# Late logits behind the transposes, and an earlier slot for the turned attention rows, in a graph layer with nucleus attention

## The chip, the cores and the metric

The kernel runs on one core of a Trainium2 chip. TensorE (PE) multiplies and transposes, VectorE (DVE), ScalarE (ACT) and GpSimd (POOL) compute, and SyncE (SP) issues most of the DMA. The metric is the device time of one execution in microseconds (us). Three runs of the kernel before gave 2368.61, 2365.89 and 2368.04 us.

## What is computed

There are N = 3327 nodes with 256 features and a dense 0/1 adjacency matrix. A first graph layer is followed by a second one of two steps. One step of the second layer is, cut to what matters:

```
Q, K   = Xa @ W1, Xa @ W3
logits = Q @ W2 @ K.T                       # 3327 x 3327
keep   = the largest of each row until their softmax mass reaches 0.9
A      = softmax(logits where keep, else -inf)
Xf, Xb, Xa = Rf @ Xf, Rb @ Xb, A @ Xa       # Rf, Rb: scaled adjacency
Z      = Z + Xf @ U1[s] + Xb @ U2[s] + Xa @ U3[s]
```

After the two steps come a residual and a layer norm. The sort of the reference is replaced in the kernel by a search for a cut on the exponentials of each row.

## The kernel before

Rows are padded to 26 tiles of 128. The second layer is an outer loop over its two steps (s = 0 and s = 1 in the code, "the first step" and "the second step" here) and in each a loop over 26 row tiles, so there are 52 passes. All orders are written out by hand: each engine has its own program, and the engines wait for each other by semaphores alone. There is no scheduler.

A pass t of the loop does, per engine:

- PE (`step` in the tensor block): `logits(t + 2, LOGITS_EARLY)`, the first two of four column chunks of the logits two tiles ahead. Then it waits for `probs_ready` of tile t and turns the kept probabilities of tile t (`window`, 26 blocks of 128 columns) in seven groups of up to four into the two PSUM banks `flip_ps`, group g in bank g % 2, line 818. Before group g (from 2 on) it waits until ACT has copied group g - 2 to `probs_t`. Between the groups stand the two late chunks of logits(t + 2): chunk 2 after group 2, chunk 3 after group 4 (`LATE_AFTER`). Then come A @ Xa (line 827, "the product"), four transposes of the diffused rows (line 833) and `diffuse`: 26 blocks with two matmuls each (line 804), for tile t + 1. Inside `diffuse`, before block number `KEPT_AT` = 20, `turn_kept` turns the attention rows `ht` of tile t (line 792). After it come the next queries and keys (line 749, first step only) and the products with U (lines 844 to 850).
- DVE (`step` in the vector block): the cut search on the exponentials (two passes over the row at line 1065), the ranking of the largest (lines 1195 to 1218), the kept probabilities (line 1246, in the second step line 1238 too), then `kept_inv` (line 1372), which raises `probs_ready`. Right after it DVE copies the two early logit chunks of tile t + 2 out of PSUM (line 1050). The two late chunks of tile t + 2 are copied in the next pass: in the first step after the search has evaluated one cut (a pass at line 1065 stands ahead of them), in the second step before that, with some small operations ahead only. After the late chunks DVE raises `logits_copied`.
- ACT: copies each turned group to `probs_t` (line 637), then waits for `logits_copied`, makes the exponentials of tile t + 2 (line 584) and evaluates trial cuts (lines 601 and 603). Only behind those stands the copy of the product to `ht` (line 646), for which `turn_kept` waits on PE. Behind `turn_kept` ACT copies the turned rows (lines 655 and 656), for which line 749 waits.

The logit chunks pass through two PSUM tensors `lg`: chunks 0 and 2 through one, 1 and 3 through the other. Three chunks have 512 columns a half, the last has 128. A turned group is complete for ACT when its last transpose is done. The last two tiles of each step have no tile t + 2, so their passes turn the 26 blocks with no logits in between.

Of the kernel before, what the change touches and what calls it, by code (L numbers as in the profile page):

```python
# [46 lines left out]
TAKE = 3.0e38  # L47
MARGIN = 10.0
TRIES = 4.0
KEPT_AT = 20  # L50
LATE_AFTER = (2, 4)
OVER = 1.000001

HALVES = ((0, NT // 2), (NT // 2, NT))
# [6 lines left out]
LOGITS_LATE = list(range(min(2, NL), NL))  # L61
# [11 lines left out]
def graph_layers(nc, x, adj, w0, b0, w1, w2, w3, u1, u2, u3, gamma, beta, out):  # L73
    ctx = ExitStack()
    with ctx:
# [248 lines left out]
        def tiles_loop(eng, body):  # L324


            with eng.Fori(0, NT // 2 - 1) as i:
                for b in range(2):
                    body(i * 2 + b, i, b)
            for b in range(2):  # L330
                body(NT - 2 + b, NT // 2 - 1, b)

        def tile_of(m, b):
            return m + HALF_T * b
# [12 lines left out]
        def is_last(t):  # L347
            return isinstance(t, int) and t == NT - 1

        def tile3(buf, t):  # L350

            return buf[:, t, :] if isinstance(t, int) else buf[:, bass.ds(t, 1), :].rearrange("p a d -> p (a d)")
# [328 lines left out]
        def _(pe):  # L681
# [64 lines left out]
            def query_key(b):  # L746

                for c in range(DC):
                    last = T.matmul(flip_ps[0][:, 0:P], flat(wqk[:, c, 1 - b:3 - b, :]), xt[:, c, :], start=(c == 0), stop=(c == DC - 1))
                last.then_inc(qk_step, 1)  # L750
# [24 lines left out]
            for s in range(2):  # L775
                r0, r1 = DA * s, DA * (s + 1)

                def logits(t, b, uses, chunks):
                    pe.wait_ge(q_in[s][b], DMA * 2 * uses)
                    for c in chunks:  # L780
                        c0, w = LOGIT_CHUNKS[c]
                        pe.wait_ge(logits_used[s], t * NL + c + 1)
                        for h in range(2):
                            last = T.matmul(lg[c % 2][:, h * CHUNK:h * CHUNK + w], q_tile[b][DA * h:DA * (h + 1), :],  # L784
                                            k_all[DA * h:DA * (h + 1), s, c0:c0 + w], start=True, stop=True)
                        last.then_inc(logits_ready[s], 1)

                def turn_kept(t, b):

                    pe.wait_ge(xa_ready[s], t + 3)  # L790
                    for c in range(DC):
                        last = T.transpose(pv_ps[:, D + c * P:D + (c + 1) * P], ht[b][:, c * P:(c + 1) * P], ident[:, :])
                    last.then_inc(x_turned[s], 1)

                def diffuse(t, b, uses, kept=None):

                    pe.wait_ge(s_in[s][b], DMA * uses)
                    pe.wait_ge(fb_ready[s], t + 1)
                    width, src = (D, parts) if s == 0 else (2 * D, both)
                    for k in range(NT):  # L800
                        if kept is not None and k == KEPT_AT:
                            turn_kept(*kept)
                        for part in range(2):
                            last = T.matmul(s_ps[:, 0:width], s_tile[b][:, k, :], src[:, k, part, :],  # L804
                                            start=(k == 0 and part == 0), stop=(k == NT - 1 and part == 1))
                    last.then_inc(s_done[s], 1)

                def step(t, m, b):
                    more = not (isinstance(t, int) and t >= NT - 2)
                    if more:  # L810
                        logits(t + 2, b, m + 2, LOGITS_EARLY)

                    pe.wait_ge(probs_ready[s], t + 1)
                    for g, (k0, n) in enumerate(P_GROUPS):
                        if g >= 2:
                            pe.wait_ge(p_moved[s], t * NG + g - 1)
                        for k in range(n):
                            last = T.transpose(flip_ps[g % 2][:, k * P:(k + 1) * P],  # L818
                                               window[:, (k0 + k) * P:(k0 + k + 1) * P], ident[:, :])
                        last.then_inc(p_flipped[s], 1)  # L820
                        if more and g in LATE_AFTER:
                            logits(t + 2, b, m + 2, [LOGITS_LATE[LATE_AFTER.index(g)]])

                    pe.wait_ge(y_out[s], t + 1)
                    pe.wait_ge(p_moved[s], (t + 1) * NG)
                    for k in range(NT):
                        last = T.matmul(pv_ps[:, 0:D], probs_t[:, k * P:(k + 1) * P], xcur[:, k, :], start=(k == 0),  # L827
                                        stop=(k == NT - 1))
                    last.then_inc(pv_done[s], 1)

                    pe.wait_ge(fb_ready[s], t + 2)
                    for c in range(2 * DC):
                        last = T.transpose(flip_ps[1][:, c * P:(c + 1) * P], xfb[:, c * P:(c + 1) * P], ident[:, :])
                    last.then_inc(fb_turned[s], 1)
                    if is_last(t):
                        turn_kept(t, b)
                    else:
                        diffuse(t + 1, 1 - b, m + 1 + b, kept=(t, b))
                    pe.wait_ge(x_t_ready[s], t + 1)
                    if s == 0:  # L840
                        query_key(b)

                    if s == 0:
                        T.matmul(pv_ps[:, 0:D], ident[:, :], tile3(xcur, tile_of(m, b)), start=True, stop=False)
                    else:
                        pe.wait_ge(y_loaded[1], DMA * (t + 1))
                        T.matmul(pv_ps[:, 0:D], ident[:, :], y_in[:, :], start=True, stop=False)
                    for j, turned_part in enumerate((xfbt[:, 0:DC, :], xfbt[:, DC:2 * DC, :], xt[:, :, :])):
                        for c in range(DC):
                            last = T.matmul(pv_ps[:, 0:D], turned_part[:, c, :], u_sb[:, j, c, :], start=False,  # L850
                                            stop=(j == 2 and c == DC - 1))
                    last.then_inc(y_done[s], 1)
                    if s == 0:
                        pe.wait_ge(qk_out, t + 2)
                if s == 1:
                    pe.wait_ge(xa_in, DMA)
                    pe.wait_ge(lo_ready[0], NT + 1)
                pe.wait_ge(u_in[s], DMA * 3)
                pe.wait_ge(k_mean, s + 1)
                for t in range(2):  # L860
                    logits(t, t, 1, LOGITS_EARLY + LOGITS_LATE)
                diffuse(0, 0, 1)
                tiles_loop(pe, step)

        @block.vector
# [568 lines left out]
```

## Time and profile before

| what | value |
|---|---|
| median of three runs | 2368.04 us |
| the profiled execution | 2368.61 us |
| its span, first to last instruction | 2366.9 us |
| PE busy (matmul) | 1934.3 us, 82% |
| DVE busy | 1722.1 us, 73% |
| ACT busy | 1219.0 us, 52% |
| granted clock of PE, mean | 0.939 |

The shares are means over parts with different limits: the adjacency and the first layer end near 440 us, the first step of the second layer runs from there to about 1300 us, the second step to about 2300 us. The page's matmul times are pipelined, so the ends of neighbours overlap. The profiled time is 0.6 us above the median.

### The profile page before, as it was taken

The page shows a single profiled execution, that of the slowest core. Times are in us where ns is not written, and L with a number is a line of the kernel's source. Part 1 is how long each engine was busy: PE and PEld are TensorE (multiplying, and loading weights), DVE is VectorE, ACT ScalarE, POOL GpSimd, SP SyncE. Part 2 cuts the span into 40 slices and gives each one's busy share as a digit, 9 for nine tenths or more (in the row PEclk, how much of TensorE's full clock was granted, in tenths as well). Part 3 has the DMA queues.
Part 4 walks back from the last instruction along what each step waited for, and adds up shares of the span by engine and source line. Part 5 has one row for each costly group of instructions (what it writes and reads, how often), then busy time and mean ns, then how long its engine had stood idle before and what let it go on. Part 6 is the DMA issues. An engine that isn't in the chain of part 4 may idle for free.

```text
span 2366.9 us, 38368 instructions
## 1 busy us (share of the span) xinstructions
PE 1934.3 (82%) x12364; PEld 1437.2 (61%) x12364; DVE 1722.1 (73%) x4419; ACT 1219.0 (52%) x1886; POOL 68.1 (3%) x115
## 2 busy tenths in 40 slices
PE   0888884469999999999567469999898999999980
PEld 0777773257777777777456146656566566665660
DVE  5111116288888888888884388898888988888857
ACT  1111113456666666666332557667576675666720
POOL 0000002100000000000000000000000000000000
PEclk9999997689999999999789689999999999999995
DMA  4555550211111111111010210110100101001003
GB/s 109 134 144 143 143 131 35 83 37 41 41 41 41 41 41 41 41 41 41 21 39 12 88 36 18 35 35 18 35 24 30 35 18 35 32 21 35 17 20 120
DMA packets 59226, 123.87 MB, mean 52 GB/s; under 512 B 13491, under 2 KB 45617, under 8 KB 58928
## 3 DMA queue, kind: packets, MB, share of 16 engines
q1 hardware_dynamic: 45872, 93.58, 11.6%
q0 software_dynamic: 3744, 22.14, 5.3%
q10 hardware_dynamic: 9568, 7.67, 1.0%
q8 instruction: 16, 0.26, 0.0%
q14 instruction: 26, 0.21, 0.0%
HBM read 107.99 MB, written 37.49 MB: 61 GB/s over the span
## 4 chain that ended last, share of the span: by engine, by line
PE 44%; DVE 31%; DVEq 12%; issue 7%; ACT 3%; DMA 2%; SPq 0%; ACTq 0%
PE bank L827 13%; PE bank L731 7%; PE bank L804 6%; DVE stats L1195 5%; PE bank L818 5%; DVE window L1065 5%; PE lg L784 4%; DVE scraps L1065 4%; DVEq L1370 3%; PE bank L850 3%; DVEq L1242 2%; DVE window L1238 2%; DVE s_tile L941 2%; DVE sorted_e L1204 1%; PE bank L705 1%
## 5 line engine op out<-in xcount | busy, mean ns | idle before, releaser
L827 PE MATMUL bank<-xcur,probs_t 128*128 128x256 f32 x2704 | 597.4, 381 | 37.9 <-ACT probs_t L637 37.9
L827 PEld LDWEIGHTS bank<-xcur,probs_t 128*128 128x128 f32 x2704 | 509.5, 190 | 117.5 <-ACT probs_t L637 47.1
L637 ACT ACTIVATE probs_t<-bank 128x512 f32<-128x512 f32 (+1 forms) x364 | 190.7, 565 | 310.4 <-PE bank L818 310.3
L818 PE MATMUL bank<-ident,window 128*128 128x128 f32 x1352 | 208.5, 298 | 151.7 <-DVE kept_inv L1372 139.9
L818 PEld LDWEIGHTS bank<-ident,window 128*128 128x128 f32 x1352 | 157.1, 150 | 253.7 <-DVE kept_inv L1372 163.4
L804 PE MATMUL bank<-both,s_tile 128*128 128x512 f16 x1352 | 300.1, 379 | 0.0
L1050 DVE TENSOR_SCALAR_CACHE_REDUCE expo<-lg 128x1024 f32 (+1 forms) x208 | 205.1, 1022 | 82.1 <-PE lg L784 65.9
L603 ACT ACTIVATE turned<-expo,found 128x3327 uint8<-128x3327 f32 x78 | 239.6, 3071 | 5.4
L601 ACT ACTIVATE turned<-expo,found 128x3327 uint8<-128x3327 f32 x78 | 239.3, 3068 | 3.7
L584 ACT ACTIVATE expo<-expo,neg_max 128x3327 f32<-128x3327 f32 x52 | 159.7, 3070 | 155.4 <-DVE neg_max L1059 155.4
L784 PE MATMUL lg<-k_t,q_tile 64*128 64x512 f32 (+1 forms) x832 | 202.2, 588 | 45.1 <-DMA q_tile<-q_scratch 23.8
L1195 DVE MAX8 stats<-window 128x8 f32<-128x208 f32 (+1 forms) x780 | 238.8, 383 | 0.0
L804 PEld LDWEIGHTS bank<-both,s_tile 128*128 128x128 bf16 x1352 | 132.3, 98 | 148.0
L1065 DVE SCALAR_TENSOR_TENSOR window<-expo,mine 128x3327 f32 (+1 forms) x54 | 198.9, 3684 | 5.6 <-issue 4.1
L1065 DVE SCALAR_TENSOR_TENSOR scraps<-expo,mine 128x3327 uint8 (+1 forms) x52 | 191.4, 3681 | 0.0
L731 PE MATMUL bank<-parts,s_tile 128*128 128x256 f16 x1352 | 170.9, 272 | 17.4 <-DVE s_tile L941 17.4
L804 PE MATMUL bank<-parts,s_tile 128*128 128x256 f16 x1352 | 155.9, 273 | 0.0
L850 PE MATMUL bank<-u_sb,turned 128*128 128x256 f32 x624 | 143.2, 379 | 0.0
L784 PEld LDWEIGHTS lg<-k_t,q_tile 64*128 64x128 f32 x832 | 72.4, 199 | 114.6 <-issue 85.0
L804 PEld LDWEIGHTS bank<-parts,s_tile 128*128 128x128 bf16 x1352 | 132.2, 98 | 14.8
L943 DVE TENSOR_TENSOR s_tile<-s_tile,q_stage 128x128 bf16 (+1 forms) x26 | 5.9, 226 | 176.5 <-PE bank L733 176.5
L850 PEld LDWEIGHTS bank<-u_sb,turned 128*128 128x128 f32 x624 | 118.6, 190 | 16.1
(226 smaller groups left out, 2179.9 us busy)
## 6 DMA issues: line engine op xcount, KB each, us to landing
s_tile<-s_scratch SPq DMA_DIRECT2D x52, 832.0 KB, 4.6
s_scratch<-s_tile SPq DMA_DIRECT2D x26, 832.0 KB, 3.4
expo<-in_adj POOLq DMA_DIRECT2D x25, 831.8 KB, 7.1
x_scratch<-both SPq DMA_DIRECT2D x1, 3328.0 KB, 9.5
q_tile<-q_scratch SPq DMA_DIRECT2D x104, 32.0 KB, 3.3
xa_scratch<-ht ACTq DMA_DIRECT2D x26, 128.0 KB, 1.7
y_scratch<-y_tile ACTq DMA_DIRECT2D x26, 128.0 KB, 1.7
xcur<-xa_scratch SPq DMA_DIRECT2D x1, 3328.0 KB, 12.2
```

The source lines that it names most:

```text
L601: A.activation(unused, expo[b][:, 0:N], ACT.Sign, scale=-1.0, bias=tried[b][r], accum_out=signs[:, :])
L603: A.activation(unused, expo[b][:, 0:N], ACT.Relu, scale=-1.0, bias=tried[b][r], accum_out=lack[:, :])
L637: A.activation(probs_t[:, k0 * P:(k0 + n) * P], flip_ps[g % 2][:, 0:n * P], ACT.Copy).then_inc(p_moved[s], 1)
L731: T.matmul(s_ps[:, 0:D], s_tile[b][:, k, :], parts[:, k, part, :], start=(k == 0 and part == 0), stop=(k == NT - 1 and part == 1), skip_gr ...
L784: last = T.matmul(lg[c % 2][:, h * CHUNK:h * CHUNK + w], q_tile[b][DA * h:DA * (h + 1), :], k_all[DA * h:DA * (h + 1), s, c0:c0 + w], star ...
L804: last = T.matmul(s_ps[:, 0:width], s_tile[b][:, k, :], src[:, k, part, :], start=(k == 0 and part == 0), stop=(k == NT - 1 and part == 1))
L818: last = T.transpose(flip_ps[g % 2][:, k * P:(k + 1) * P], window[:, (k0 + k) * P:(k0 + k + 1) * P], ident[:, :])
L827: last = T.matmul(pv_ps[:, 0:D], probs_t[:, k * P:(k + 1) * P], xcur[:, k, :], start=(k == 0), stop=(k == NT - 1))
L850: last = T.matmul(pv_ps[:, 0:D], turned_part[:, c, :], u_sb[:, j, c, :], start=False, stop=(j == 2 and c == DC - 1))
L1050: V.tensor_scalar(exps_of_halves(b, c0, c0 + w), lg[c % 2][:, :].rearrange("p (h n) -> p h n", h=2)[:, :, 0:w], 1.0, None, ALU.mult, ALU.m ...
L1065: V.scalar_tensor_tensor(out=out, in0=exps(b, 0, N), scalar=cut, in1=exps(b, 0, N), op0=ALU.is_lt, op1=ALU.mult, accum_out=under[:, :])
L1195: V.max(out=best[:, w * 8:(w + 1) * 8], in_=window[:, w * way:(w + 1) * way])
```

## The change

The two late logit chunks are no longer put between the transposes: both are issued after the seventh group and ahead of the product. `KEPT_AT` goes from 20 to 18, so that two blocks (four matmuls) of `diffuse` that stood ahead of `turn_kept` stand behind it. Nothing is added or taken away, and no other engine's program changes. Since one line of constants is gone, line numbers of the changed kernel are lower by one.

```diff
-KEPT_AT = 20
-LATE_AFTER = (2, 4)
+KEPT_AT = 18
...
                         last.then_inc(p_flipped[s], 1)
-                        if more and g in LATE_AFTER:
-                            logits(t + 2, b, m + 2, [LOGITS_LATE[LATE_AFTER.index(g)]])
+                    if more:
+                        logits(t + 2, b, m + 2, LOGITS_LATE)
```

This is PE's order in a pass of the first step before, from the last early chunk to the product. `lg` is a logit chunk and `bank<-ident,window` are turned groups; the REGISTER_ALU and ISA rows are addresses and waits.

```order
272 L784 MATMUL lg<-k_t,q_tile 128x512 x2
274 L818 MATMUL bank<-ident,window 128x128 x8
276 L818 MATMUL bank<-ident,window 128x128 x4
278 L784 MATMUL lg<-k_t,q_tile 128x512 x2
280 L818 MATMUL bank<-ident,window 128x128 x4
282 L818 MATMUL bank<-ident,window 128x128 x4
284 L784 MATMUL lg<-k_t,q_tile 128x128 x2
286 L818 MATMUL bank<-ident,window 128x128 x4
288 L818 MATMUL bank<-ident,window 128x128 x2
290 L827 MATMUL bank<-xcur,probs_t 128x256 x26
```

And this is the same place in the changed kernel. The passes of the second step are changed in the same way.

```order
272 L783 MATMUL lg<-k_t,q_tile 128x512 x2
274 L817 MATMUL bank<-ident,window 128x128 x8
276 L817 MATMUL bank<-ident,window 128x128 x4
278 L817 MATMUL bank<-ident,window 128x128 x4
280 L817 MATMUL bank<-ident,window 128x128 x4
282 L817 MATMUL bank<-ident,window 128x128 x4
284 L817 MATMUL bank<-ident,window 128x128 x2
286 L783 MATMUL lg<-k_t,q_tile 128x512 x2
288 L783 MATMUL lg<-k_t,q_tile 128x128 x2
290 L826 MATMUL bank<-xcur,probs_t 128x256 x26
```

Chunk 2 moved behind fourteen transposes that it stood ahead of, chunk 3 behind six. The second place is `diffuse` of the first step, on PE, before; `bank<-ident,ht` is `turn_kept`, and `turned,wqk` are the next queries and keys.

```order
293 L804 MATMUL bank<-parts,s_tile 128x256 x40
295 L792 MATMUL bank<-ident,ht 128x128 x2
296 L804 MATMUL bank<-parts,s_tile 128x256 x12
297 L749 MATMUL bank<-turned,wqk 128x128 x2
```

In the changed kernel the same place on PE reads so:

```order
293 L803 MATMUL bank<-parts,s_tile 128x256 x36
295 L791 MATMUL bank<-ident,ht 128x128 x2
296 L803 MATMUL bank<-parts,s_tile 128x256 x16
297 L748 MATMUL bank<-turned,wqk 128x128 x2
```

Four matmuls moved from ahead of `turn_kept` to behind it.

## Rows read from the trace of the kernel before

**Rows 1.** The page, part 4: the chain that ended last, by engine.

```profile
PE 44%; DVE 31%; DVEq 12%; issue 7%; ACT 3%; DMA 2%; SPq 0%; ACTq 0%
```

**Rows 2.** Waits, 500 to 1100 us: who waited for whom, total us, times, longest.

```profile
DVE expo L1050 <- PE lg L784: 31.5, 20, 3.2
```

**Rows 3.** Waits, 1340 to 2240 us.

```profile
PE bank L818 <- DVE kept_inv L1372: 67.8, 24, 26.6
DVE expo L1050 <- PE lg L784: 1.0, 2, 0.7
```

**Rows 4.** Timeline, first step: start, us, engine, line, work [idle before, releaser].

```profile
931.39 1.99 PE L784 MATMUL lg<-k_t,q_tile 64*128 64x512 f32 x8
932.57 1.22 DVE L1050 TENSOR_SCALAR_CACHE_REDUCE expo<-lg 128x1024 f32 x1 [1.42 <-PE lg L784]
933.31 1.09 PE L818 MATMUL bank<-ident,window 128*128 128x128 f32 x8
934.01 1.08 ACT L637 ACTIVATE probs_t<-bank 128x512 f32<-128x512 f32 x2 [2.12 <-PE bank L818]
934.66 0.66 PE L818 MATMUL bank<-ident,window 128*128 128x128 f32 x4 [0.25 <-ACT probs_t L637]
935.24 1.13 PE L784 MATMUL lg<-k_t,q_tile 64*128 64x512 f32 x4
936.30 1.09 PE L818 MATMUL bank<-ident,window 128*128 128x128 f32 x8
937.33 0.49 PE L784 MATMUL lg<-k_t,q_tile 64*128 64x128 f32 x4
937.75 0.87 PE L818 MATMUL bank<-ident,window 128*128 128x128 f32 x6
938.44 0.87 ACT L637 ACTIVATE probs_t<-bank 128x512 f32<-128x512 f32 x2 [0.36 <-PE bank L818]
939.37 11.49 PE L827 MATMUL bank<-xcur,probs_t 128*128 128x256 f32 x52 [0.74 <-ACT probs_t L637]
940.40 1.23 DVE L1050 TENSOR_SCALAR_CACHE_REDUCE expo<-lg 128x1024 f32 x1 [0.34 <-issue]
```

**Rows 5.** Timeline, first step, around the turning of ht.

```profile
925.57 0.47 ACT L646 ACTIVATE ht<-bank,kept_inv 128x256 f32<-128x256 f32 x1 [0.23 <-issue]
926.30 0.38 PE L792 MATMUL bank<-ident,ht 128*128 128x128 f32 x2
926.41 1.30 PEld L804 LDWEIGHTS bank<-parts,s_tile 128*128 128x128 bf16 x12
927.27 0.38 ACT L656 ACTIVATE turned<-bank 128x256 f32<-128x256 f32 x1
```

**Rows 6.** Timeline, second step, a pass at full clock.

```profile
1560.86 1.09 PE L818 MATMUL bank<-ident,window 128*128 128x128 f32 x8 [2.26 <-DVE kept_inv L1372]
1562.79 1.13 PE L784 MATMUL lg<-k_t,q_tile 64*128 64x512 f32 x4
1566.03 1.23 DVE L1050 TENSOR_SCALAR_CACHE_REDUCE expo<-lg 128x1024 f32 x1 [0.34 <-issue]
```

**Rows 7.** Timeline, second step, a slowed pass, the one behind it, and the step's first.

```profile
1451.02 2.73 PE L818 MATMUL bank<-ident,window 128*128 128x128 f32 x12 [2.24 <-DVE kept_inv L1372]
1487.63 1.09 PE L818 MATMUL bank<-ident,window 128*128 128x128 f32 x8 [1.04 <-DVE kept_inv L1372]
1379.87 2.08 PE L784 MATMUL lg<-k_t,q_tile 64*128 64x512 f32 x4
```

**Rows 8.** Timeline, last pass of the first step: no logits among the transposes.

```profile
1276.04 1.09 ACT L637 ACTIVATE probs_t<-bank 128x512 f32<-128x512 f32 x2 [0.42 <-PE bank L818]
1279.38 0.44 PE L818 MATMUL bank<-ident,window 128*128 128x128 f32 x2 [0.20 <-ACT probs_t L637]
```

**Rows 9.** Timeline, last but one pass of the second step: no logits either.

```profile
2255.85 1.10 PE L818 MATMUL bank<-ident,window 128*128 128x128 f32 x8 [3.73 <-DVE kept_inv L1372]
2260.80 0.20 PEld L818 LDWEIGHTS bank<-ident,window 128*128 128x128 f32 x2 [0.37 <-ACT probs_t L637]
```

## The prediction

> **What bounds the kernel now.** I read the chain of work that ended last first: PE holds 44% of it, DVE and its sequencer 43% [rows 1]. That is two different bounds, and the waits of each step tell them apart. In the first step DVE waits for the early logits of PE in every pass, 31.5 us in 20 passes [rows 2]: PE sets the pace. In the second step DVE waits for PE's logits twice, for 1.0 us in all, and PE waits for DVE's `kept_inv` in all 24 passes [rows 3]: DVE sets the pace, and anything that makes DVE wait there lengthens the pass by the same amount. Then I read one pass of each step in the timeline. I call F the start of a pass's first transposes.
>
> **The late chunks, first step.** Before, the product starts 6.06 us after F (933.31 to 939.37) [rows 4]. The transposes without logits can be read in the pass that has none: from ACT's first copy to PE's last group 3.34 us (1276.04 to 1279.38) [rows 8]. ACT's first copy starts at F + 0.70 [rows 4], so the last group comes at F + 4.04. Four transposes take 0.58 us until the next work starts (934.66 to 935.24), so two take 0.29: chunk 2 starts at F + 4.33. It lasts 1.13 us and lets the next work start after 1.06; chunk 3 lets it start after 0.42 (937.33 to 937.75) [rows 4]. So chunk 2 is complete at F + 5.46, before at F + 3.06, and the product starts at F + 4.33 + 1.06 + 0.42 = F + 5.81, 0.25 us earlier. ACT's last copy is over by then. The gain is the idle time of PE between the groups, most of which the chunks had already filled. DVE takes chunk 2 at 940.40, which is F + 7.09, so here the later chunk is covered by DVE's own pass over the row.
>
> **turn_kept, first step.** Is the product's 0.25 us kept? PE turns `ht` at 926.30, and ACT has it ready at 925.57 + 0.47 = 926.04 [rows 5]. A handover from ACT to PE takes 0.06 us (938.44 + 0.87 = 939.31 to 939.37 [rows 4]), so the earliest start is 926.10. ACT's side of this doesn't move: `ht` stands behind the exponentials and the trial cuts, and they start from DVE's late copies, which follow in a fixed row from the early logits at the start of the pass. So only 0.20 of the 0.25 us could be had even with KEPT_AT = 20. With 18 PE arrives four matmuls earlier, at 0.109 us each (1.30 us of weight loads for 12 [rows 5]), that is 0.44 us: at 926.30 - 0.25 - 0.44 = 925.61. It waits until 926.10, and then has sixteen matmuls left rather than twelve. The pass becomes 0.44 - 0.20 = 0.24 us longer. What the earlier turning could save is a wait behind it, and there is little: ACT's copies end at 927.65, and the twelve weight loads end at 927.71 [rows 5]. In the 20 steady passes (those of [rows 2]) this is 4.8 us. The first pass and the one behind a repeated search start at the low clock, and their `ht` is ready long before; the earlier product gives some 0.5 us in each. Sum of the first step: 4 us slower. Bounds: -5 us (20 x -0.25, if `ht` didn't bind) and +9 us (20 x 0.44, if the product came no earlier).
>
> **The late chunks, second step.** DVE has only small operations ahead of the late copies here. It takes chunk 2 at 1566.03, which is F + 5.17, and it didn't wait for it: the chunk starts at 1562.79 and is complete at F + 3.06 [rows 6]. That is a slack of 2.1 us. The change moves the end of chunk 2 by 2.40 us, to F + 5.46. With a handover from PE to DVE of 0.05 us (931.39 + 1.13 = 932.52 to 932.57 [rows 4]) DVE starts at F + 5.51. It waits, and everything of DVE behind it is late by 0.34 us. Chunk 3 is ready by then. Queued behind the waiting copy on DVE are the rest of the cut search, the ranking and the next `kept_inv`, for which PE waits; ACT's exponentials wait for the copy too, with time to spare. So in a pass at full clock the cost is 0.34 us. `KEPT_AT` costs and gives nothing here, as PE has time.
>
> **The same in slowed passes.** Ahead of F PE idles in this step, and in some passes the granted clock is at its lower level, 1.2 GHz, in the transposes: at 1451.02 twelve last 2.73 us [rows 7], where eight and four at 2.4 GHz are done 2.0 us after F. Of the 15 passes of this view whose idle time ahead is 2.2 us, 7 are slowed; of the 8 with at most 1.2 us, none, and 1487.63 is the one behind the slowed pass shown [rows 7]. The chain copy, transposes, copy, transposes gets longer then, and chunk 2 now stands at its end. The trace has such a pass without logits: the last group comes at 2260.80, F + 4.95 [rows 9]. Add 0.4 for it and 1.13 for the chunk at the high clock or 2.08 at the low one (1379.87 [rows 7]): chunk 2 is complete between F + 6.5 and F + 7.4, and DVE is late by 1.4 to 2.3 us. I take 1.5, near the lower end, since the slowed passes of before are at the high clock again by the time of chunk 3. Idle time ahead of F becomes 2.26 + 0.34 + 0.25 = 2.85 us at full clock, and 1.04 + 1.5 = 2.5 us behind a slowed pass, so the 8 safe passes are safe no longer. At the old rate of 7 in 15, 11 of 23 passes would be slowed; with more idle time I take 13. That is 13 x 1.5 + 10 x 0.34 = 22.9 us, and 2 us for the first pass of the step, which starts behind a long wait. Bounds: 24 x 0.34 = 8 us (never slowed) and 24 x 2.3 = 55 us (always, up to chunk 2).
>
> Here a page argues against the change. The Trainium skill, "TensorE: Matmul & The Clock Gate", section "A second HAM failure mode: psum-queue depth-cycling", says that work that goes round a few PSUM banks with small idle gaps between its groups makes the clock swing between its two levels. The 26 transposes round two banks are this pattern, and of the two passes shown that have them unbroken one ran at 2.4 GHz [rows 8] and one lost it on the way [rows 9], so the trace agrees in part.
>
> **Sum.** Against the profiled execution's own 2368.6 us (span 2366.9 and 1.7 around it, 0.6 above the median): 4 + 2 + 22.9 = 29, so 2397 us.
>
> **Rivals.**
> - The clock stays up. DVE waits only 0.34 us a pass, 8 us, plus 4 to 5: 2381 us. For it: 16 of 24 passes were at full clock. Against it: more idle time ahead of every pass.
> - The clock is low in every pass of the second step through chunk 2: 55 + 4, 2427 us. For it: the pass of [rows 9] lost its clock after eight transposes. Against it: the one of [rows 8] didn't, and the slowed passes of before had recovered within some 4 us.
> - DVE doesn't wait: if the groups alone pass faster than 3.34 us and chunk 2 is ready by F + 5.1, the second step costs nothing, and the first step's +4 and -5 leave 2366 to 2372 us. It needs 0.34 us; the row of the groups alone is a measured one in this very kernel.
> - Faster: the first step takes the 0.25 us of each product, because `ht` comes earlier than I think, and the second step gives nothing back: 20 x 0.25 plus 1, 2363 us. It decides where `ht` is ready by 925.6, 0.4 us before its row. Nothing in the profile speaks for it but that PE's transposes no longer stop for logits.
>
> **How the numbers follow.** About 0.2% (4.7 us) either way can't be told from no change. Forecast, DVE late in both kinds of pass, 2385 to 2411 us: 0.67. Clock stays up, 2378 to 2385: 0.14. Always low, above 2411: 0.07. DVE doesn't wait, within 0.2%: 0.07. Faster: 0.05. Slower is therefore 0.88, same 0.07, faster 0.05. The range 2378 to 2412 us takes in the forecast and the first rival and leaves out the rest, some 0.19.
>
> **What would show it.** In the changed profile the first group of waits should have DVE's late copy (now line 1049) waiting for PE's logits in nearly all passes of the second step, some 25 us in total, where it was 1.0 us. The second step's passes should take 36.9 us at full clock and about 38.1 us slowed, before 36.6 (1451.02 to 1487.63 [rows 7]); more of them should begin with slow transposes. In the first step the product should start 5.8 us after F, PE should wait for ACT's `ht` ahead of line 791, and a steady pass should be 0.24 us longer. The prediction is wrong if DVE's copy in the second step still follows its own work, or if line 791 waits and the pass is no longer all the same.

## The result, and the profile after

The changed kernel takes 2405.86 us (median of four runs, 2404.57 to 2407.76), the kernel before 2366.97 us in the same comparison: a ratio of 1.0165, 95% interval 1.0147 to 1.0182. That is 39 us slower, where 29 were forecast. The profiled execution took 2408.84 us with a span of 2406.6 us, before 2368.61 and 2366.9.

The waits of the two steps in the changed kernel, first 500 to 1105 us, then 1340 to 2290 us (who waited for whom, total us, times, longest us). Every line number of the changed kernel is one lower than before.

```profile
DVE expo L1049 <- PE lg L783: 35.0, 20, 1.9
...
PE bank L817 <- DVE kept_inv L1371: 100.3, 24, 26.6
DVE expo L1049 <- PE lg L783: 46.5, 24, 2.5
```

The last line answers to the second of [rows 3], which was 1.0 us in two waits: DVE's copy of chunk 2 now waits in all 24 passes. Each of these waits has 0.34 us in it that the copy's own preparation took before too (the "issue" of [rows 6]), so 46.5 - 24 x 0.34 = 38.3 us are new, and that is the result to within 1 us. The second step grew by 38.2 us, from the first `kept_inv` to the last but one (878.8 us before, 917.1 us after). PE waits for DVE longer than before (100.3 us for 67.8) because it is through with its part while DVE is late. The page of the changed profile shows the shift of the bound, in its part 4:

```profile
DVE 34%; PE 31%; DVEq 13%; ACT 12%; issue 7%; DMA 2%; ACTq 1%; SPq 0%
```

Against [rows 1] PE has gone from 44% to 31% and ACT from 3% to 12%.

A pass of the second step in the changed kernel, from the timeline (start, us, engine, line, work, idle before):

```profile
1569.07 0.16 DVE L1371 RECIPROCAL kept_inv<-cells 128x1 f32 x1 [0.18 <-issue]
1569.29 4.66 PE L817 MATMUL bank<-ident,window 128*128 128x128 f32 x24 [3.22 <-DVE kept_inv L1371]
1574.16 0.44 PE L817 MATMUL bank<-ident,window 128*128 128x128 f32 x2 [0.22 <-ACT probs_t L636]
1574.53 1.35 PE L783 MATMUL lg<-k_t,q_tile 64*128 64x512 f32 x8
1575.89 1.23 DVE L1049 TENSOR_SCALAR_CACHE_REDUCE expo<-lg 128x1024 f32 x1 [1.75 <-PE lg L783]
```

F is 1569.29. PE sat idle for 3.22 us ahead of it (2.26 in [rows 6]). The first 24 transposes take 4.66 us; the mean granted clock from F to the end of the transposes is 0.68. Chunk 2 begins at F + 5.24, and DVE starts its copy at F + 6.60 rather than F + 5.17. All 24 passes of the step with late chunks have slow transposes, where 8 had them before. The mean granted clock of 1400 to 2240 us is 0.95, before 0.99. In every fifth pass (the fourth of the step, the ninth and so on) the low clock lasts through all, or all but one, of the 26 transposes:

```profile
1683.48 6.04 PE L817 MATMUL bank<-ident,window 128*128 128x128 f32 x26 [3.20 <-DVE kept_inv L1371]
```

Why it is every fifth isn't settled.

The same part in the first step, with the turning of `ht` (line 791) of that pass:

```profile
935.24 1.09 PE L817 MATMUL bank<-ident,window 128*128 128x128 f32 x8
936.58 1.15 PE L817 MATMUL bank<-ident,window 128*128 128x128 f32 x8 [0.25 <-ACT probs_t L636]
937.92 1.15 PE L817 MATMUL bank<-ident,window 128*128 128x128 f32 x8 [0.20 <-ACT probs_t L636]
939.27 0.44 PE L817 MATMUL bank<-ident,window 128*128 128x128 f32 x2 [0.19 <-ACT probs_t L636]
939.64 1.35 PE L783 MATMUL lg<-k_t,q_tile 64*128 64x512 f32 x8
942.33 1.23 DVE L1049 TENSOR_SCALAR_CACHE_REDUCE expo<-lg 128x1024 f32 x1 [0.34 <-issue]
...
956.61 0.47 ACT L645 ACTIVATE ht<-bank,kept_inv 128x256 f32<-128x256 f32 x1
957.14 0.20 PEld L791 LDWEIGHTS bank<-ident,ht 128*128 128x128 f32 x2 [0.65 <-ACT ht L645]
957.42 1.91 PE L803 MATMUL bank<-parts,s_tile 128*128 128x256 f16 x16
...
964.65 1.09 PE L817 MATMUL bank<-ident,window 128*128 128x128 f32 x8
```

Here the transposes are fast, though they are unbroken too. The product starts at F + 5.68 (940.92), DVE's copy doesn't wait, and PE waits 0.65 us for `ht`, as was said. The pass is 964.65 - 935.24 = 29.41 us long; it alternates with 29.49, and was 29.19 before.

### The profile page after: what moved, and what is told of

Its sections match the earlier page's. It is cut to its first block, busy times and chain, and to the rows that moved or that the text cites. A ratio compares the mean times of both kernels' runs of the same rounds, so it can differ in the third digit from the quotient of the medians.

```text
span 2406.6 us, 38368 instructions
## 1 busy us (share of the span) xinstructions
PE 1959.0 (81%) x12364; PEld 1462.6 (61%) x12364; DVE 1722.7 (72%) x4419; ACT 1223.4 (51%) x1886; POOL 68.3 (3%) x115
## 4 chain that ended last, share of the span: by engine, by line
DVE 34%; PE 31%; DVEq 13%; ACT 12%; issue 7%; DMA 2%; ACTq 1%; SPq 0%
DVE scraps L1064 7%; PE bank L730 7%; PE bank L817 6%; DVE stats L1194 5%; DVE window L1064 4%; PE lg L783 4%; ACT turned L600 3%; ACT turned L602 3%; DVEq L1369 3%; PE bank L826 3%; ACT expo L583 3%; PE bank L849 3%; PE bank L803 3%; DVEq L1241 2%; DVE window L1237 2%
## 5 line engine op out<-in xcount | busy, mean ns | idle before, releaser
L817 PE MATMUL bank<-ident,window 128*128 128x128 f32 x1352 | 242.3, 337 | 193.4 <-DVE kept_inv L1371 172.7
L817 PEld LDWEIGHTS bank<-ident,window 128*128 128x128 f32 x1352 | 182.3, 170 | 281.4 <-DVE kept_inv L1371 196.5
L783 PE MATMUL lg<-k_t,q_tile 64*128 64x512 f32 (+1 forms) x832 | 181.8, 556 | 45.6 <-DMA q_tile<-q_scratch 23.8
```

Of the source, the lines that this page charges most:

```text
L817: last = T.transpose(flip_ps[g % 2][:, k * P:(k + 1) * P], window[:, (k0 + k) * P:(k0 + k + 1) * P], ident[:, :])
```

## The experiments

The changes are told against the kernel before, unless it says otherwise. All ratios are to the kernel before.

**One half of the change at a time.** `e1_late_only` is the changed kernel with `KEPT_AT` back at 20:

```diff
-KEPT_AT = 18
+KEPT_AT = 20
```

> Both late chunks behind the seventh group in both steps, KEPT_AT left at 20. Theory (each half of the change costs for itself: the chunk order through DVE's wait in the second step, KEPT_AT through PE's wait for ht in the first): the second step stays some 38 us longer than before, the first loses the 0.44 us of the four matmuls and becomes shorter than before by 0.14 us in 20 passes and by 3 us in the two passes that start at the low clock; 33 us above the kernel before, ratio 1.014. Rival (KEPT_AT shares in the second step's loss): the ratio falls clearly below 1.010.

It took 2400.46 us, ratio 1.0142 (1.0126 to 1.0157), 33 us slower than before, as forecast. `e2_kept_only` is the other half:

```diff
-KEPT_AT = 20
+KEPT_AT = 18
```

> KEPT_AT = 18 alone, the late chunks between the groups as before. Theory: PE reaches line 792 0.44 us earlier, waits for ACT's ht and has four more matmuls behind it; the steady pass of the first step is set by ht, as in the changed kernel, 29.44 us for 29.19, 20 times 0.25 is 5 us slower, ratio 1.002. The second step stays the same. Rival (turned rows that are ready sooner save a wait at line 749): up to 2 us faster, ratio 0.999.

It took 2370.15 us, ratio 1.0012 (1.0003 to 1.0021), about 3 us slower. Its steady pass is 29.40 and 29.49 us in turn, as in the changed kernel, which makes the 5 us of the forecast. The three passes of the first step that follow a long wait give 1.5 us back (31.23, 30.55 and 27.50 us for 31.53, 31.46 and 27.77). All of it lies ahead of the product, where they have fewer slow transposes than before (13, 12 and 22 for 16, 16 and 26), so it isn't `KEPT_AT` that gives it. The chunks' order alone costs 33 us; `KEPT_AT` costs 3 us alone and 5 us on top of the order (2405.86 to 2400.46).

**One step at a time.** `e3_first_step` has the late chunks at the end in the first step alone:

```diff
-                        if more and g in LATE_AFTER:
+                        if s == 1 and more and g in LATE_AFTER:
                             logits(t + 2, b, m + 2, [LOGITS_LATE[LATE_AFTER.index(g)]])
+                    if s == 0 and more:
+                        logits(t + 2, b, m + 2, LOGITS_LATE)
```

> Late chunks behind the seventh group in the first step only, as before in the second, KEPT_AT 20. Theory: product 0.37 us earlier in the first step, of which ht lets 0.14 us through in 20 passes, and some 3 us in the two passes that start at the low clock: 6 us faster than before, ratio 0.9976. Rival (what PE gains is lost in the wait for ht altogether): no difference, ratio 1.000.

It took 2360.83 us, ratio 0.9972 (0.9962 to 0.9982), 7 us faster than before, where 6 were forecast. `e4_second_step` has 0 and 1 exchanged in both conditions:

> Late chunks behind the seventh group in the second step only, as before in the first, KEPT_AT 20. Theory: the whole loss is here, DVE waits 1.4 to 2.2 us for chunk 2 in all 24 passes: 38 us slower than before, ratio 1.016. Rival (part of the loss is elsewhere): clearly less than 1.014.

It took 2405.87 us, ratio 1.0164 (1.0148 to 1.018), 38 us slower. In its second step DVE waits 46.5 us in 24 waits, to the digit as in the changed kernel. The same edit is worth -7 us in the step that PE bounds and +38 us in the step that DVE bounds. Together they make 32 us, and e1, which has it in both steps, measured 33.

**The order or the clock?** In `e5_after_fill8` the changed kernel's PE does eight matmuls of no use in the idle time of the second step. What they write is overwritten by the transposes.

```diff
+                    if s == 1 and more:
+                        for k in range(8):
+                            T.matmul(flip_ps[0][:, :], both[:, 0, 0, 0:P], both[:, 0, 0, :], start=True, stop=True)
+
                     pe.wait_ge(probs_ready[s], t + 1)
```

> The changed kernel with eight extra matmuls (512 columns, results overwritten) in the second step, in PE's idle time between the early logits and the wait for kept_inv: some 1.8 us of PE work a pass. Theory (most of the wait is the low clock that follows the 3.2 us of idle time): the transposes run at 2.4 GHz, chunk 2 is complete at F + 5.5, DVE waits 0.4 us a pass instead of 1.8, the pass takes 37.0 us for 38.1; 12 us above the kernel before, ratio 1.005, of which 2 us are the first pass. Rival (the order alone makes the wait, the clock does not matter): unchanged at 1.0165, or more.

It took 2382.88 us, ratio 1.0069 (1.0052 to 1.0085): 23 us faster than the changed kernel by doing more, and 16 us slower than before, where 12 were forecast. A pass of its second step, from the timeline:

```profile
1411.20 1.90 PE L814 MATMUL bank<-both 128*128 128x512 f16 x8
1414.48 1.09 PE L821 MATMUL bank<-ident,window 128*128 128x128 f32 x8 [1.38 <-DVE kept_inv L1375]
1418.52 0.44 PE L821 MATMUL bank<-ident,window 128*128 128x128 f32 x2 [0.20 <-ACT probs_t L636]
1418.88 1.35 PE L783 MATMUL lg<-k_t,q_tile 64*128 64x512 f32 x8
1420.24 1.23 DVE L1053 TENSOR_SCALAR_CACHE_REDUCE expo<-lg 128x1024 f32 x1 [0.92 <-PE lg L783]
```

With the extra matmuls only 1.38 us are idle ahead of F, and the transposes run at 2.4 GHz in all passes that have late chunks but the first. Chunk 2 starts at F + 4.40 for 5.24 above. The pass takes 37.18 us; with slow transposes it took 38.10, and before the change 36.61. So of the 1.49 us that a usual pass got longer, 0.57 belong to the order and 0.92 to the clock.

The order's part was forecast at 0.34 us. Two things make the difference. Chunk 2 starts at F + 4.40 rather than 4.33, and the copy starts 0.23 us after the chunk's end (1418.88 + 1.13 = 1420.01, then 1420.24) rather than 0.05. The second comes from the form of the wait. In the loop DVE's program has the late copy's wait as an instruction of its own, ahead of the copy; in the passes written out behind the loop the copy carries it. From the instruction order of DVE, in the loop and behind it:

```
628 L1049 ISA [waits logits_ready_1]
629 L1049 TENSOR_SCALAR expo,maxes<-lg 128x2x512
...
812 L1049 TENSOR_SCALAR expo,maxes<-lg 128x2x512 [waits logits_ready_1]
```

And so the changed kernel's last pass with late chunks, which is behind the loop, has the short handover (2262.83 + 1.13 = 2263.96, then 2264.01):

```profile
2262.83 1.35 PE L783 MATMUL lg<-k_t,q_tile 64*128 64x512 f32 x8
2264.01 1.23 DVE L1049 TENSOR_SCALAR_CACHE_REDUCE expo<-lg 128x1024 f32<-128x1024 f32 x1 [2.00 <-PE lg L783]
```

A late copy in the loop of another run, that of chunk 3 in `e8_chunk3_late` below, has the long handover too (1756.73 + 0.49 = 1757.22, then 1757.41). That it is the form of the wait is read from these two kinds of passes; no run changed the form alone.

`e6_before_fill8` puts the same eight matmuls into the kernel before.

> The kernel before with the same eight extra matmuls in the second step. Theory: the passes no longer start slowed, but DVE did not wait for chunk 2 in those either, so the time stays: ratio 1.000 within 0.002. Rival (the low clock cost something before too): faster by up to 8 us, ratio 0.997. If PE's spare time is too short for them: slower.

It took 2367.62 us, ratio 1.0002 (0.9992 to 1.0011). The 23 passes behind the first all run their transposes at full clock, most of them behind 0.4 us of idle time, and nothing is gained. One of them starts so in its timeline:

```profile
1596.67 1.09 PE L822 MATMUL bank<-ident,window 128*128 128x128 f32 x8 [0.38 <-DVE kept_inv L1376]
```

So the seven slowed passes behind the first of the step were free in the kernel before: chunk 2 had 2.1 us of slack, and slow transposes took less than that. The first pass is slow in e6 too, and there DVE waits for chunk 3, 0.66 us before and 0.40 us in e6.

**How much idle time slows a pass?** `e7_after_fill4` is e5 with four extra matmuls in place of eight.

> The changed kernel with four extra matmuls, some 0.9 us, so that about 2.3 us of idle time are left ahead of the transposes, as before the change. Theory (the share of slowed passes follows from the idle time): about half of the passes are slowed, some 25 us above the kernel before, ratio 1.010. Rival (any gap between the groups, not the idle time ahead, lowers the clock): all passes slowed, ratio 1.016.

It took 2391.17 us, ratio 1.0105 (1.0088 to 1.0122), 24 us slower than before, where 25 were forecast. Two passes that follow each other in its timeline:

```profile
1564.61 1.09 PE L821 MATMUL bank<-ident,window 128*128 128x128 f32 x8 [2.24 <-DVE kept_inv L1375]
1570.36 1.22 DVE L1053 TENSOR_SCALAR_CACHE_REDUCE expo<-lg 128x1024 f32 x1 [0.92 <-PE lg L783]
1601.78 5.39 PE L821 MATMUL bank<-ident,window 128*128 128x128 f32 x26 [2.21 <-DVE kept_inv L1375]
1608.45 1.23 DVE L1053 TENSOR_SCALAR_CACHE_REDUCE expo<-lg 128x1024 f32 x1 [1.84 <-PE lg L783]
```

Both have 2.2 us of idle time ahead. In the first DVE copies at F + 5.75, in the second the 26 transposes take 5.39 us for the 4.47 at full clock (the mean granted clock over them is 0.70), and DVE copies at F + 6.67. Of the 23 passes behind the first, 10 are slowed, all with this idle time. Before the change it was 7 of 15.

**Which chunk?** `e8_chunk3_late` leaves chunk 2 in its place.

```diff
-LATE_AFTER = (2, 4)
+LATE_AFTER = (2, 6)
```

> Chunk 2 behind the third group as before, chunk 3 alone behind the seventh, both steps, KEPT_AT 20. Theory (it is chunk 2 that DVE waits for): chunk 3 is wanted only 1.15 us after chunk 2 is, at F + 6.3, and is complete at F + 5.7 at full clock and at F + 7 in a slowed pass: 0 to 8 us slower than before, ratio 1.000 to 1.003. Rival (either chunk at the end costs the same): ratio above 1.010.

It took 2382.71 us, ratio 1.0070 (1.0053 to 1.0087), 16 us slower: between the two theories, and outside both. A usual pass of its second step:

```profile
1750.13 1.09 PE L818 MATMUL bank<-ident,window 128*128 128x128 f32 x8 [1.87 <-DVE kept_inv L1372]
1752.52 2.08 PE L784 MATMUL lg<-k_t,q_tile 64*128 64x512 f32 x4
1755.30 1.23 DVE L1050 TENSOR_SCALAR_CACHE_REDUCE expo<-lg 128x1024 f32 x1 [0.34 <-issue]
1756.73 0.49 PE L784 MATMUL lg<-k_t,q_tile 64*128 64x128 f32 x4
1757.41 0.42 DVE L1050 TENSOR_SCALAR_CACHE_REDUCE expo<-lg 128x256 f32 x1 [0.87 <-PE lg L784]
```

The copy of chunk 2 starts at F + 5.17 and doesn't wait, as forecast. The copy of chunk 3 waits 0.87 us. The mechanism is the one of the theory, chunk 3 complete only at F + 7.1 in a slowed pass; the miss is in the number of such passes, 20 of 24 and not 8. They had less idle time ahead than before, 1.87 us, and lost the clock only after the first eight transposes. Seventeen in a row were slowed, the last fifteen at 37.53 to 37.58 us each; then at 2050.54 one kept the clock behind the same 1.87 us of idle time, and of the five that follow two were slowed. So the share of slowed passes is no function of the idle time alone: 17 of 19 behind 1.9 us here, 7 of 15 behind 2.2 us before the change. Why the row of slowed passes broke isn't settled.

**Can the gain of e3 be raised?** In e3 PE still waits for `ht`. From the timeline of `e3_first_step`:

```profile
660.96 0.47 ACT L646 ACTIVATE ht<-bank,kept_inv 128x256 f32<-128x256 f32 x1
661.49 0.20 PEld L792 LDWEIGHTS bank<-ident,ht 128*128 128x128 f32 x2 [0.20 <-ACT ht L646]
662.58 0.38 ACT L656 ACTIVATE turned<-bank 128x256 f32<-128x256 f32 x1
663.01 0.52 PEld L749 LDWEIGHTS bank<-turned,wqk 128*128 128x128 f32 x4
```

`e9_first_kept21` sets `KEPT_AT = 21` in it, `e10_kept21_only` in the kernel before.

> As e3_first_step (late chunks behind the seventh group in the first step only), with KEPT_AT = 21. In e3 PE waits 0.20 to 0.30 us for ht ahead of line 792, and has 12 matmuls behind it. Theory: PE comes 0.22 us later, hardly waits, and has 10 matmuls behind it; ACT's copies of the turned rows take 1.35 us from there, so 0.1 us a pass is gained before line 749 waits for them: 2 us faster than e3, ratio to the kernel before 0.9965. Rival (line 749 waits for all that is gained): as e3, 0.9972.

> The kernel before with KEPT_AT = 21 alone. Theory: here the product comes 0.37 us later than in e3, so PE reaches line 792 at 22.30 us after F, 0.3 us behind ht, and line 749 then waits for ACT's copies: the pass gets 0.1 us longer or stays, 0 to 2 us slower, ratio 1.000 to 1.001. Rival (the sooner the rest of diffuse is done the better): 0.999.

e9 took 2360.66 us, ratio 0.9973 (0.9963 to 0.9984), no different from e3: the rival was right. The wait has only moved, to the line behind ACT's copies, which end at 661.42 + 0.38 = 661.80. From the timeline of e9:

```profile
661.42 0.38 ACT L656 ACTIVATE turned<-bank 128x256 f32<-128x256 f32 x1
661.85 0.52 PEld L749 LDWEIGHTS bank<-turned,wqk 128*128 128x128 f32 x4 [0.20 <-ACT turned L656]
```

e10 took 2370.50 us, ratio 1.0012 (1.0003 to 1.0021), 3 us slower, just above the 0 to 2 us of its theory: its steady pass is 29.33 us. So 20 is the best of 18, 20 and 21 in the kernel before. The chain from ACT's `ht` over PE's two transposes and ACT's two copies to line 749 is what binds the first step once the product is early enough, and with the product early (18 in the changed kernel, 20 in e3, 21 in e9) no other place of `turn_kept` was faster than 20.

## Why the prediction was right or wrong, point by point

The direction, the step in which the time is lost and DVE's wait for chunk 2 were right. The share of slowed passes was not, and it makes the 10 us between 29 and 39: 10 more passes at 1.5 us instead of 0.34 are 12 us. The smaller misses nearly cancel: the first step came out 3 us and the first pass of the second step 1 us below the sum, the slowed passes 3 us above it (1.62 us each on average). The state that came, every pass slowed, is the one of the rival "always low", to which the prediction gave 0.07. That the time still lies in the range, 6 us below its end, is in part luck: the rival's own price was too high.

- **What bounds each step: right.** e3 and e4 show it: the same edit has opposite signs in the two steps.
- **The product 0.25 us earlier in the first step: right, a little small.** It came 0.37 us earlier (F + 5.68). After the wide chunk 2 the narrow chunk 3 takes only 0.22 us more (1.35 for both together), where I added 0.42 from its old place among the transposes.
- **PE waits for `ht`, the pass gets 0.24 us longer: right.** It got 0.22 and 0.30 us longer in turn, 5.1 us over the steady passes. That `ht` is fixed against the start of the pass was right too: it is ready 21.9 us after F in both kernels.
- **The first step 4 us slower in all: mis-sized.** It came out at 1 us. The two passes at the low clock gained 1.3 us each, and the last two of the step 0.7 each, 3.9 together, where I had put 1. The last two have no late chunks; the first of them had 26 slow transposes before and 13 now, and for the other no cause is shown.
- **DVE late by 0.34 us at full clock: mis-sized.** It is 0.57 us, measured in e5, for the two reasons told there; in the changed kernel no pass was at full clock. I had taken the handover from the early copy, which has another form of wait.
- **1.4 to 2.3 us in a slowed pass, 1.5 taken: right, a little small.** 18 of the 23 later passes lost 1.4 to 1.5 us, four 2.1 to 2.2, the last 1.9; the first lost 1.0, where I had 2.
- **13 of 23 passes slowed: wrong.** It was all 23, and DVE's waits for the late chunks came to 46.5 us and not 25. The step that failed is the idle time: I set it to 2.85 us behind a fast pass and 2.5 us behind a slowed one. For the latter I kept the old start of the product in a slowed pass, F + 7.26. In the changed kernel the product of such a pass mostly starts at F + 6.6, so PE is done sooner while DVE is later, and the idle time is 2.24 + 1.49 - (6.60 - 6.05) = 3.18 us, the 3.2 us of the trace. Behind a fast pass it would have been the same, 2.24 + 0.57 + 0.37 = 3.18 us, as DVE's delay and the gain of the product were both forecast too small. e7 shows that the two kinds of pass leave the same idle time: 2.2 us behind both, after the extra matmuls. Behind 3.2 us all 23 passes were slowed. e5 shows the other end, where filled idle time keeps these passes fast, and e7 the mixture between.
- **The slowed passes were free before: not priced in the prediction, implied by the slack, and shown by e6** for all but the first of the step.

The rival in which the clock stays up would have given 2381 us, and e5 shows that state at 2383: it was a real alternative, and 1.8 us less of idle time on PE decide between the two (3.2 to 1.4). The rival in which every pass is low was right on the count, but not on the price (1.6 and not 2.3 us a pass).

The page that I weighed, the Trainium skill's "TensorE: Matmul & The Clock Gate", section "A second HAM failure mode: psum-queue depth-cycling", says that going round PSUM banks with small gaps lets the clock swing. The first step of the changed kernel has just this pattern in its 20 steady passes, with gaps of 0.2 us between the groups [the timeline of the first step above], and its mean granted clock from 560 to 1080 us is 1.00. There the trace doesn't agree; here the gaps inside the transposes did nothing by themselves, and every slowed pass of the second step had 1.9 us or more of idle time ahead of it.

## What to carry to other kernels

Before moving work that one engine makes for another, ask for the slack of the taker: here it was 2.1 us, the move took 2.4 even at full clock, and the overdraw came back in every pass. Where two stages share the code and differ in what bounds them, try the order in each alone; late chunks at the end in the first step only, as in e3, are 7 us faster than the kernel before and 45 us faster than the changed one. And when a wait lengthens the idle time of TensorE, look whether its clock falls behind it, and count that as part of the price: it was 0.92 of 1.49 us here, and matmuls of no use in the gap took it away.

## What the runs showed of the hardware

- In the second step the granted clock fell to its lower level in the transposes behind 3.2 us of idle time in all 23 passes of the changed kernel (and in all 23 of e1 and of e4), behind 2.2 us in 7 of 15 (before) and 10 of 23 (e7), behind 1.9 us in 17 of 19 passes of e8, and behind 1.4 us or less in none (before, e5, e6). In most passes a part of the 26 transposes was slow, in every fifth of the changed kernel all or all but one (6.04 us for 4.47). In most slowed passes of e8 the slow stretch began only after the first eight transposes.
- 1.9 us of matmuls of no use in each pass of the second step made the changed kernel 23 us faster (2405.86 to 2382.88 us).
- Two handovers from PE to DVE took 0.05 and 0.23 us, the second where the wait is an instruction of its own ahead of the copy.
